# Global attention: sixteenth maximum units handled in pairs through the score banks, maxima turned by VectorE and DMA

## What was changed

Of each row block's 16 units, two (heads 0 and 1, keys 0 to 511) become a pair: TensorE writes both into one of the two score buffers, which pairs and scores now take in turn, ScalarE copies both to SBUF, and GpSimd folds 512 columns to 128 by three operations (difference, clamp, sum) at 512 columns in all and three at 256. VectorE reduces those 128 columns beside its 14 units. The split maxima are turned by a VectorE transpose of 32x32 blocks, written to DRAM and read back into the query stack by four DMAs, in place of TensorE's products with the identity and ScalarE's copies. The units lead by a whole step and 20, the pairs by six row blocks. TensorE's order inside four key tiles is given by `ORDER`, and the loads of the next group's stacks are issued in four pieces between rows. The bf16 identity and its load are dropped.

```diff
@@ -819,14 +819,23 @@
     KT, NQ, NQT, NKB = NTB, SEQ // QC, QC // P, SEQ // 512
     NGRP = NG0
     STEPS = NGRP * NQ
-    NU = HPG * NQT * NKB
+    NROW = STEPS * NQT
+    PER_ROW = HPG * NKB - 2
+    FOLDED = 128
     K = len(PAIRS) * HD0 + NPART
+    ORDER = ("S00 S01 M0 S10 S11 M0 V M0 E M1 M1",
+             "S00 M1 S01 S10 S11 M0 V M1",
+             "S00 S01 M1 M0 S10 S11 V",
+             "S00 S01 M0 M1 M0 S10 S11 V M1")
     with ExitStack() as ctx:
         k = Kit(nc, ctx, "fa_")
         pe_ = k.sb("pexp", [P, 2, HPG, QC])
+        pair_out, excess = k.sb("pair", [P, 2, 2, 512]), k.sb("excess", [P, 2, 256])
+        pair_max = k.sb("pair_max", [P, 2, 2, FOLDED])
         mxb = k.sb("mxb", [P, NQT, HPG, NKB])
         mx, mr = k.sb("mx", [P, NQT, HPG]), k.sb("mr", [P, NQT, HPG])
-        mpart = k.sb("mpart", [P, NQT, HPG, NPART], BF16)
+        mpart = k.sb("mpart", [P, NQT, 32], BF16)
+        mT = k.sb("mT", [P, NQT, 32], BF16)
         oS = k.sb("oS", [P, QC])
         rs = k.sb("rs", [P, NQT * HPG])
         pM = k.ps("pM", [P, 3, 512])
@@ -834,8 +843,9 @@
         pO = k.ps("pO", [P, 512])
         stacked = [[k.sem(f"stacked{p}_{j}") for j in range(HPG)] for p in range(2)]
         v_in, max_ps, max_sb, max_done = k.sem("v_in"), k.sem("max_ps"), k.sem("max_sb"), k.sem("max_done")
-        m_split, m_ps, m_row = k.sem("m_split"), k.sem("m_ps"), k.sem("m_row")
-        s_ps, e_sb, pv_done = k.sem("s_ps"), k.sem("e_sb"), k.sem("pv_done")
+        padded, m_split, turned, m_out = k.sem("padded"), k.sem("m_split"), k.sem("turned"), k.sem("m_out")
+        m_row = [k.sem(f"m_row{i}") for i in range(2 * NQT)]
+        pair_ps, pair_done, folded, pv_done = k.sem("pair_ps"), k.sem("pair_done"), k.sem("folded"), k.sem("pv_done")
         halved, signed = k.sem("halved"), k.sem("signed")
         o_sb, o_tp, o_out = k.sem("o_sb"), k.sem("o_tp"), k.sem("o_out")
         block = ctx.enter_context(nc.Block())
...
+        LEAD, PAIR_LEAD, PAIR_AT, TURN_LAG, OUT_KT = 20, 6, 4, 4, 1
+        order = [o.split() for o in ORDER]
+        halves = [int(tok[1]) for o in order for tok in o if tok[0] == "M"]
+        assert len(halves) == PER_ROW and halves.count(0) == PER_ROW // 2
+        def of_row(s):
+            left = {r: [(2 * jj + r, kb) for jj in range(HPG // 2) for kb in range(NKB) if (jj, kb) != (0, 0)]
+                    for r in range(2)}
+            return [(s,) + left[halves[(i - LEAD) % PER_ROW]].pop(0) for i in range(PER_ROW)]
+        units = [u for s in range(NROW) for u in of_row(s)]
+        ordinal = {u: i for i, u in enumerate(units)}
+        program = []
+        done = 0
+        def put_unit():
+            nonlocal done
+            if done < len(units):
+                program.append(("unit",) + units[done])
+                done += 1
+        def put_pair(s):
+            if s < NROW:
+                program.append(("pair", s))
+        put_pair(0)
+        while done < NQT * PER_ROW + LEAD:
+            if done % PER_ROW == PAIR_AT and done // PER_ROW + 1 < PAIR_LEAD:
+                put_pair(done // PER_ROW + 1)
+            put_unit()
         for n in range(STEPS):
             for kt in range(KT):
...
+                for tok in order[kt % 4]:
+                    if tok[0] == "S":
+                        program.append(("score", n, kt, int(tok[1]), int(tok[2])))
+                    elif tok[0] == "V" and (n or kt):
+                        program.append(("times_v",) + ((n, kt - 1) if kt else (n - 1, KT - 1)))
+                    elif tok == "E":
+                        put_pair(n * NQT + kt // 4 + PAIR_LEAD)
+                    elif tok[0] == "M":
+                        put_unit()
                 if kt == OUT_KT and n:
-                    put(closing.setdefault((n, kt), []), ("output", n - 1))
-        last = []
-        put(last, ("output", STEPS - 1))
-        assert done >= len(units) and not rows_due
+                    program.append(("output", n - 1))
+        program += [("times_v", STEPS - 1, KT - 1), ("output", STEPS - 1)]
+        assert done == len(units)
+        stream = [use for use in program if use[0] in ("unit", "output")]
         index = {use: i for i, use in enumerate(stream)}
-        ordinal = {u: i for i, u in enumerate(units)}
-        def pair(hp):
-            return slice(2 * hp, 2 * hp + 2)
+        pairs = [use for use in program if use[0] == "pair" or (use[0] == "score" and use[4] == 1)]
+        place = {("exp",) + use[1:4] if use[0] == "score" else use: i for i, use in enumerate(pairs)}
         def bank(use):
             return pM[:, index[use] % 3, :]
+        def pair_banks(i):
+            return slice(2 * (i % 2), 2 * (i % 2) + 2)
...
+            def rows(s):
+                n, qt = divmod(s, NQT)
+                sp.wait_ge(turned, s + 1)
+                sp.dma_start(scratch["rows"][s], mT[:, qt, :]).then_inc(m_out, 16)
+                sp.wait_ge(m_out, 16 * (s + 1))
+                parts = scratch["rows"][s].rearrange("(g c) q -> c g q", g=4)
+                q0 = n % NQ * QC + qt * P
+                for r in range(2):
+                    for jj in range(HPG // 2):
+                        c = (2 * jj + r) * NPART
+                        sp.dma_start(qst[max_rows(r), n // NQ % 2, jj, q0:q0 + P].rearrange("c (g q) -> c g q", g=4),
+                                     parts[c:c + NPART]).then_inc(m_row[s % (2 * NQT)], 16)
+            load(1, stack_moves(1))
+            FIRST_ROW, OVER = NQT + 2, 4
+            for s in range(NROW):
+                rows(s)
+                gi, piece = divmod(s - FIRST_ROW, NQ * NQT)
+                gi += 1
+                if 2 <= gi < NGRP and piece < OVER:
+                    if piece == 0:
+                        sp.wait_ge(o_out, (gi - 1) * NQ)
+                    moves = stack_moves(gi)
+                    size = len(moves) // OVER
+                    load(gi, moves[piece * size:(piece + 1) * size])
...
-            def split(n, qt):
-                pool.wait_ge(max_done, n * NQT + qt + 1)
-                pool.wait_ge(m_ps, max(n * NQT + qt + 1 - NQT, 0))
+            def split(s):
+                qt = s % NQT
+                pool.wait_ge(max_done, s + 1)
+                pool.wait_ge(turned, max(s + 1 - NQT, 0))
                 high, rest = mx[:, qt, :], mr[:, qt, :]
+                parts = mpart[:, qt, 0:HPG * NPART].rearrange("p (j i) -> p j i", i=NPART)
                 for i in range(NPART):
-                    last = nc.gpsimd.tensor_copy(mpart[:, qt, :, i], high)
+                    last = nc.gpsimd.tensor_copy(parts[:, :, i], high)
                     if i + 1 < NPART:
                         pool.drain()
-                        nc.gpsimd.tensor_tensor(out=rest, in0=high, in1=mpart[:, qt, :, i], op=ALU.subtract)
+                        nc.gpsimd.tensor_tensor(out=rest, in0=high, in1=parts[:, :, i], op=ALU.subtract)
                         pool.drain()
                         high = rest
                 last.then_inc(m_split, 1)
+            def fold(s):
+                pool.wait_ge(pair_done, place["pair", s] + 1)
+                both = pair_out[:, s % 2, :, :]
+                for half, to in ((256, both[:, :, 0:256]), (FOLDED, pair_max[:, s % 2, :, :])):
+                    one, other, over = both[:, :, 0:half], both[:, :, half:2 * half], excess[:, :, 0:half]
+                    nc.gpsimd.tensor_tensor(out=over, in0=other, in1=one, op=ALU.subtract)
+                    pool.drain()
+                    nc.gpsimd.tensor_scalar(over, over, 3e38, 0.0, ALU.min, ALU.max)
+                    pool.drain()
+                    last = nc.gpsimd.tensor_tensor(out=to, in0=one, in1=over, op=ALU.add)
+                    if half > FOLDED:
+                        pool.drain()
+                last.then_inc(folded, 1)
+            nc.gpsimd.memset(mpart[:, :, :], 0.0)
+            pool.drain()
             take(0)
             take(1)
-            for n in range(STEPS):
+            fold(0)
+            for s in range(NROW):
+                split(s)
+                if s + 1 < NROW:
+                    fold(s + 1)
+                n, qt = divmod(s, NQT)
                 gi = n // NQ
-                if n % NQ == 2 and 2 <= gi + 1 < NGRP:
-                    pool.wait_ge(o_out, gi * NQ)
+                if n % NQ == 2 and qt == 0 and 2 <= gi + 1 < NGRP:
+                    pool.wait_ge(o_out, (gi - 1) * NQ + NQ)
                     take(gi + 1)
-                for qt in range(NQT):
-                    split(n, qt)
...
+            def product(to, s, j, kb):
+                n, qt = divmod(s, NQT)
+                gi, q0 = n // NQ, n % NQ * QC + qt * P
+                if gi and (gi, j) not in seen:
+                    seen.add((gi, j))
+                    pe.wait_ge(stacked[gi % 2][j], loaded(gi))
+                rows = stack(j)
+                return nc.tensor.matmul(to, qst[rows, gi % 2, j // 2, q0:q0 + P],
```

(174 more changed lines are left out.)

2 lines of the change are left out of this document (removed).

## The program it belongs to

```python
x = x + _L0_attn_ref(_layernorm(x), w_qkv, w_proj, b_proj)   # the stage of the change
x = x + _L0_ffn_ref(...); x = x + _L1_attn_ref(...); x = x + _L1_ffn_ref(...)

def _L0_attn_ref(x, w_qkv, w_proj, b_proj):   # x here: (2, 2048, 128)
    qkv = jnp.einsum('bnc,cd->bnd', x, w_qkv)
    qkv = qkv.reshape(b, n, 3, 16, 8).transpose(2, 0, 3, 1, 4)
    q, k, v = qkv[0] * 8 ** -0.5, qkv[1], qkv[2]
    attn = jax.nn.softmax(jnp.einsum('bhnd,bhmd->bhnm', q, k), axis=-1)
    out = jnp.einsum('bhnm,bhmd->bhnd', attn, v)
    return jnp.einsum('bnc,cd->bnd', out.transpose(0, 2, 1, 3).reshape(b, n, c), w_proj) + b_proj
```

## The kernel as it stood

| | us |
|---|---|
| time, median of 2 runs | 2006.96 |
| the profiled execution's own time | 2001.63 |
| its span, slowest core | 1999.8 |
| TensorE matmul busy | 1690.7 (85%) |
| VectorE busy | 1553.8 (78%) |
| ScalarE busy | 1381.4 (69%) |
| GpSimd busy | 556.4 (28%) |

### One profiled run, no edit

The page is one execution under the profiler, slowest core; times in us unless marked ns, Lnnn a source line. Parts: engine busy times, 40 slices in busy tenths (PEclk is TensorE's granted clock), DMA queues, the critical chain, the costliest instruction groups (busy, mean ns, idle before and its releaser), DMA issues. The chain is left out here.

```text
span 1999.8 us, 48480 instructions; the slowest of 8 cores (1987.8 to 1999.8 us)
## 1 busy us (share of the span) xinstructions
PE 1690.7 (85%) x19037; PEld 963.2 (48%) x19037; DVE 1553.8 (78%) x2793; ACT 1381.4 (69%) x2168; POOL 556.4 (28%) x938
## 2 busy tenths in 40 slices
PE   3699999999999996434999759964999999999996
PEld 2122222222222222223788647753577777767775
DVE  6799999999999975895555445535889898979993
ACT  2168888888888886322666426753689898979995
POOL 3000001001000010110000130003877777767770
PEclk8589999999999998676999879987999999999998
DMA  3200000000000002300000230001010101010000
GB/s 103 64 1 1 1 20 14 1 1 33 1 1 1 1 1 56 84 0 0 3 3 3 48 66 4 2 12 53 13 37 24 36 13 47 24 36 23 3 2 8
DMA packets 58585, 42.26 MB, mean 21 GB/s; under 512 B 26652, under 2 KB 53728, under 8 KB 57592
## 3 DMA queue, kind: packets, MB, share of 16 engines
q1 hardware_dynamic: 57784, 38.38, 7.2%
q10 hardware_dynamic: 576, 0.79, 0.2%
HBM read 34.01 MB, written 5.05 MB: 20 GB/s over the span
## 5 line engine op out<-in xcount | busy, mean ns | idle before, releaser
L1101 DVE TENSOR_REDUCE fa_mxb<-fa_pM 128x1 f32<-128x512 f32 x1024 | 634.3, 683 | 23.1 <-PE fa_pM L992 16.1
L1090 ACT ACTIVATE fa_pexp<-fa_pS 128x1024 f32<-128x1024 f32 x512 | 495.4, 1021 | 83.9 <-PE fa_pS L1025 82.4
L992 PE MATMUL fa_pM<-A_kst,A_qst 51*128 51x512 bf16 x1024 | 350.3, 403 | 52.2 <-PEq L104 21.9
L1025 PE MATMUL fa_pS<-A_qst,A_kst 51*128 51x512 bf16 x1024 | 287.1, 382 | 3.7 <-ACT fa_pexp L1090 2.8
L1038 PE MATMUL fa_pO<-fa_pexp,A_vst 128*32 128x512 f32 x2048 | 274.1, 606 | 0.1
L2416 POOL TENSOR_TENSOR D_qc<-D_qc,D_qs 128x256 f32<-128x256 f32 x256 | 209.5, 844 | 57.3 <-DVE D_qs L2301 52.6
L992 PEld LDWEIGHTS fa_pM<-A_kst,A_qst 51*128 51x128 bf16 x1024 | 81.3, 94 | 246.2 <-DVE fa_mxb L1101 193.3
L1025 PEld LDWEIGHTS fa_pS<-A_qst,A_kst 51*128 51x128 bf16 x1024 | 75.7, 94 | 206.4 <-ACT fa_pexp L1090 172.1
L949 POOL CAST fa_mpart<-fa_mx 128x4 bf16<-128x4 f32 x64 | 12.3, 193 | 568.7 <-DVE fa_mx L1105 568.7
L2002 PE MATMUL D_pj<-D_wqk,D_xs 128*128 128x512 f32 x256 | 139.0, 628 | 8.3 <-DVE D_xs L2289 6.3
L2468 POOL TENSOR_TENSOR D_qn<-D_qc,D_rc 128x512 f32<-128x512 f32 x128 | 130.4, 1050 | 7.0 <-issue 7.0
(11 more groups left out here) (302 smaller groups left out, 3239.7 us busy)
## 6 DMA issues: line engine op xcount, KB each, us to landing
D_wqk<-L_ffn_Wqkv SPq DMA_DIRECT2D x6, 1024.0 KB, 5.3
D_wv<-L_ffn_Wqkv SPq DMA_DIRECT2D x6, 512.0 KB, 6.9
D_wo<-L_ffn_Wo SPq DMA_DIRECT2D x6, 512.0 KB, 4.2
D_w<-L_ffn_W SPq DMA_DIRECT2D x6, 341.0 KB
q_parts<-sp_parts SPq DMA_DIRECT2D x4, 384.0 KB, 2.9
k_parts<-sp_parts SPq DMA_DIRECT2D x12, 128.0 KB, 2.8
A_qst<-q_parts SPq DMA_DIRECT2D x24, 64.0 KB
A_kst<-k_parts SPq DMA_DIRECT2D x12, 128.0 KB
```

Source lines behind the costliest of these rows:

```text
L992: nc.tensor.matmul(bank(use), qst[rows, gi % 2, j // 2, q0:q0 + P], kst[rows, gi % 2, j // 2, kb * 512:(kb + 1) * 512], start=True, stop=T ...
L1025: last = nc.tensor.matmul(pS[:, 2 * hp + r, :], kst[rows, par, hp, kt * P:(kt + 1) * P], qst[rows, par, hp, q0:q0 + QC], start=True, stop= ...
L1090: nc.scalar.activation(pe_[:, kt % 2, 2 * hp:2 * hp + 2, :], pS[:, pair(hp), :], ACT.Exp, scale=float(HD0) ** -0.5).then_inc(e_sb, 1)
L1101: nc.vector.tensor_reduce(mxb[:, qt, j, kb:kb + 1], bank(use), AX.X, ALU.max).then_inc(max_sb, 1)
```

## On the chip

Faster: a run takes 0.89% less time than it did.

The kernel takes 1994.63 us (median of 27 runs; 2006.33 before, 26 runs); over the undisturbed runs the ratio is 0.9911, 95% interval 0.9885 to 0.9937. That is 18 us less (13 to 23 by the interval), where 24 were forecast; the time lies in the range, the change within 2%.

A forecast was written before the change was run, and what follows sets the result against it. The prediction took VectorE to bound the attention stage: 35 us less work, minus 5 us behind the last maximum and 6 us of new stalls, gives 24 us saved. It forecast 1983 us, range 1962 to 2010.

The forecast's parts named there:

- within 2%: Whole kernel: the forecast case of a time within 2% of before, given a chance of 0.78.
- VectorE sets the pace: Attention stage, 150 to 740 us: VectorE is busiest, 563.43 of 590 us against 487.14 for ScalarE.
- Two maxima less, one reduction, one transpose and two drains more: net 0.55 us: VectorE per row block: 1.24 us less; 0.42, 0.17 and about 0.1 more; net 0.55, 35 us over 64.
- ScalarE stays close behind: ScalarE in the attention stage: 8.9 us per row block, close behind VectorE's 9.9 and not ahead.
- GpSimd fits: GpSimd in the attention stage: folding plus the split need about 6.5 us per row block, which fits.
- No wait for the DMA round trip: Split maxima's trip through DRAM: starts some ten units' time before the scores want it, so no wait expected.
- the turning of rows and the wait for GpSimd that TensorE loses: TensorE in the attention stage: loses turning rows and a 20.2 us wait for GpSimd; no gain was counted.
- The part behind the last maximum grows by 5 us: End of the stage: scores end 21.7 instead of 19 key blocks behind, at ScalarE's roughly 2 us each; 5 us lost.
- I allow 0.1 us of new stalls per row block, 6 us: Attention stage: allowance for new stalls, with three in-order engines near 90% busy; 6 us lost.
- the work term: VectorE's work in the attention stage: net 0.55 us saved per row block, 35 us over 64.
- its way to a slower kernel: Attention stage: shared score banks and less well paired order make TensorE hold ScalarE and VectorE; row block 10.8, kernel 2035 us.

## Looking back

### Why the prediction was right, and which term was off

The main cause of the measured outcome: the change takes 0.62 us of work per row block of 128 queries off VectorE, the engine that sets the pace of this stage, and 0.23 us of it is given back, and more in the two of four row blocks beside an output, as new waits of VectorE for TensorE. From 9.84 us without waits and 10.25 with them, a row block went to 9.22 and 9.86. The attention stage went from 708.3 to 688.2 us, and the kernel to 0.9911 of its time.

What each version took, core 0, in us. Own work is a row block in the opening of the stage, where no score products run; the next column is a steady row block away from an output; waits are the difference.

| version | own work | row block | waits | stage |
|---|---|---|---|---|
| before | 9.84 | 10.25 | 0.41 | 708.3 |
| only the new route of the maxima (VectorE's transpose and DMA) and its longer lead, all 16 units on VectorE | 9.92 | 10.14 | 0.22 | 704.1 |
| the whole change | 9.22 | 9.86 | 0.64 | 688.2 |
| the change, ScalarE's copy of the pair cut from 2x512 to 2x64 columns | 9.22 | 9.70 | 0.48 | 674.4 |
| the change, one unit moved behind a pair of scores | 9.22 | 9.64 | 0.42 | 675.6 |
| both of these edits | 9.22 | 9.48 | 0.26 | 662.2 |
| the change without VectorE's reduction of the folded pair | 8.78 | 9.43 | 0.65 | 661.7 |

- **"VectorE sets the pace."** Right. With VectorE's reduction of the folded pair left out, and no work of another engine touched, VectorE's own work fell by 0.44 us, a row block by 0.43 (9.86 to 9.43) and the stage by 26.5 us.
- **"Two maxima less, one reduction, one transpose and two drains more: net 0.55 us."** Nearly: measured 0.62. Two maxima are 2 x 0.598 us, not the 1.24 taken from the mean busy time. The reduction of 256 columns took 0.42 us as estimated, 0.49 with its drain; that is the only drain more, as the edit adds one and not two. The transpose lasted 0.20 us but cost only 0.08 (9.84 to 9.92 with the new route alone), since it overlaps the units beside it. The Trainium skill (VectorE: DVE Perf Modes, The three transpose paths) says that VectorE transposes in 32x32 blocks only. The traces show the 128x32 transpose at 0.20 us; no run here tries a wider one.
- **"ScalarE stays close behind."** Right: forecast 8.9 us per row block, measured 435.4 of 500 us, 8.8 us per row block averaged over steps of 40.5 us.
- **"GpSimd fits."** Right: forecast 6.5 us per row block, measured 5.9 (293 of 500 us). With its six folding operations cut to one copy the stage took 688.9 us, as with them.
- **"No wait for the DMA round trip."** Right: no wait of TensorE for the rows stands among its waits. With the new route of the rows alone, all 16 units on VectorE, the stage took 704.1 us: the route by itself gives 4 us, and the kernel time does not show it (ratio 0.9987, 0.9964 to 1.001). The prediction named the turning of rows and the wait for GpSimd that TensorE loses, but put no time on them; 0.19 us of waits per row block went with the new route, which takes both away.
- **"The part behind the last maximum grows by 5 us."** Right: 40.9 to 44.9, 4.0 us.
- **"I allow 0.1 us of new stalls per row block, 6 us."** This is the term that was off. VectorE's own work fell by 64 x 0.62 = 39 us, the stretch of the maxima by 24.2: about 15 us net went into new waits, 9 more than allowed. That net hides two larger parts, by the waits of the table an estimate of 64 x 0.42 = 27 us added by the pairs with their order and 64 x 0.19 = 12 us of old waits removed by the new route. That the forecast still came out near is in part luck: the work term erred by 4 us and the part behind the last maximum by 1 us the other way, so 24 us were forecast, 20 came in the stage and 18 (13 to 23) in the time.

The waits that the pairs brought sit in two places. First, TensorE's fixed order had three units in a row ahead of a pair of scores in the last of every four key tiles. The third stood until VectorE, delayed by the reductions at the end of its row block, freed a bank, and the scores and the next unit stood behind it. Moving that unit behind the scores made a row block 9.64 us, the stage 675.6 us and the kernel 0.9847 (0.9819 to 0.9876) of before. Second, ScalarE's copy of the pair holds one of the two score buffers for 1.01 us, and the scores and units that are ordered behind that buffer wait. With the copy cut to 64 columns per unit a row block took 9.70 us and the stage 674.4; this also relieved ScalarE of 0.74 us of work, so that it is the buffer and not ScalarE's load is argued from the waits and not shown alone. Both edits together gave 662.2 us, 26.0 less than the change: the waits add. They are more than the 15 us net, because they are measured against the 0.22 us of waits that the route alone has: 0.38 us of the 0.42 that the pairs had added went with the two edits.

The prediction had named the shared score banks and TensorE's order as its way to a slower kernel. Both waits were there, but at some 27 us, less than the 39 us of relief.

Why the moved unit costs what it does is less certain. The reductions at the row end do make the third unit stand: with the reduction of the pair left out, TensorE's wait for a bank fell from 11.0 to 0.8 us of 500. But VectorE's waits stayed, 0.64 and 0.65 us of a row block, and the kernel before had 12.4 us of the same wait with only 0.41 us of VectorE's waits in a row block. So the length of the wait for a bank does not tell what VectorE loses. In that run VectorE was also 0.43 us faster per row block, which may have let other waits grow; no run separates the two. A version with the reduction placed elsewhere in the row block was not tried.

### What to carry to other kernels

Work taken off the pacing engine arrives only as far as the fixed orders of the engines that feed it allow. Before sizing the allowance for stalls, look for the places where an in-order feeder has several units for the pacing engine in a row ahead of another engine's work, and for buffers that a new copy holds; here these two cost 26 us of a relief of 39, and a new route that removed other waits hid 12 of it (an estimate). So run each part of a change alone: the net alone would have put the loss too low. Read the period of a steady loop from the start times of one instruction, with and without the neighbours running: the difference is the sum of all waits, the many that are too short for the view of waits among them. Do not judge a wait of the feeder for the pacing engine by its length; ask what is queued behind it.

### What the runs showed of the hardware

- Reductions of 512 columns from PSUM last 0.68 us each but start 0.598 us apart when nothing is waited for (four in a row take 2.47 us from first start to last end). The small gaps that order costs (0.1 to 0.2 us) are hidden in such overlapping groups: the view of waits put 12.3 us of 500 on VectorE waiting for TensorE, where 9.86 - 9.22 = 0.64 us per row block make about 30 in that stretch.
- GpSimd's sum and difference of 512 columns in two runs of 256 took 1.27 to 1.28 us, and 256 columns in two runs of 128 took 0.72 to 0.73. An operation of 512 columns in a later stage took 1.05; it is a product whose second input repeats values, so the runs do not show that the layout makes the difference.
- GpSimd busy for 293 of 500 us left VectorE's spacing at 0.598 us (four units in 2.47 us), the same as with 67. The Trainium skill (SBUF — State Buffer, SBUF: two separate sides) has the two engines contend for a shared port only where VectorE runs a two-port mode or has two inputs in SBUF; VectorE's reductions here have one input, most of them in PSUM, and the traces agree.
